# Three single PSUM banks for scores and three for maxima in a cross-attention, in place of two and two pairs

## What was changed

The six banks that scores and maxima use are dealt out anew. Scores go through three single banks in turn, and maxima through three single banks in place of two pairs. Each of the two matmuls of a unit signals by itself, and VectorE reduces each 512 columns by itself into `neg_spans`. The two halves of a row's maxima are joined once for each half tile, by one minimum of the negated values over 16 columns. The transpose of the maxima takes the next place of the same ring of three, and its copy counts as a release of that place; `span_place` and `turned_place` give the place of each matmul and each transpose in the ring.

```diff
+    RING = 3
+    SPANS = S // 512
...
-        ps_s = [psum(f"ps_s{i}", [P, 512]) for i in range(2)]
-        ps_max = [psum(f"ps_max{i}", [P, 2, 512]) for i in range(2)]
+        ps_s = [psum(f"ps_s{i}", [P, 512]) for i in range(RING)]
+        ps_max = [psum(f"ps_max{i}", [P, 512]) for i in range(RING)]
...
+        def turned_after(g):
+
+            return UNITS if g == 0 else min(UNITS + LEAD + 2 * (KB * g - 4), UNITS * NHALF)
+
+        def span_place(g, u, n):
+
+            return SPANS * (UNITS * g + u) + n + sum(turned_after(of) <= UNITS * g + u for of in range(NHALF))
+
+        def turned_place(g):
+
+            return SPANS * turned_after(g) + g
...
             def maximum(g, u):
-                dve.wait_ge(c_mm, UNITS * g + u + 1)
-                if u == 0:
-                    wait(dve, parts_set, g)
-                dve.tensor_reduce(neg_max[:, u:u + 1], ps_max[u % 2][:, :, :].rearrange("p t n -> p (t n)"),
-                                  AX.X, ALU.max, negate=True).then_inc(c_max, 1)
+                for n in range(SPANS):
+                    dve.wait_ge(c_mm, SPANS * (UNITS * g + u) + n + 1)
+                    if u == 0 and n == 0:
+                        wait(dve, neg_max_set, g)
+                    dve.tensor_reduce(neg_spans[:, n, u:u + 1], ps_max[span_place(g, u, n) % RING][:, :],
+                                      AX.X, ALU.max, negate=True).then_inc(max_free, 1)
 
             def parts_of_maxima(g):
-                dve.wait_ge(c_max, UNITS * g + UNITS)
+                dve.wait_ge(max_free, span_place(g, UNITS - 1, SPANS - 1) + 1)
+                wait(dve, parts_set, g)
+                dve.tensor_tensor(neg_max[:, :], neg_spans[:, 0, :], neg_spans[:, 1, :], ALU.min).then_inc(neg_max_set, 1)
+                dve.wait_ge(neg_max_set, g + 1)
...
             def maxima_by_rows(g):
...
-                dve.tensor_copy(max_t[:, :], ps_max[0][0:2 * UNITS, 0, 0:P]).then_inc(mt_evac, 1)
+                dve.tensor_copy(max_t[:, :], ps_max[turned_place(g) % RING][0:2 * UNITS, 0:P]).then_inc(max_free, 1)
...
                 for h in heads:
-                    wait(pe, exp_set, HT * n + h - 1)
-                    pe.matmul(ps_s[h % 2][:, :], ks[t % STACKS][0:ROWS, h, kb * P:(kb + 1) * P],
+                    wait(pe, exp_set, HT * n + h - RING + 1)
+                    pe.matmul(ps_s[(HT * n + h) % RING][:, :], ks[t % STACKS][0:ROWS, h, kb * P:(kb + 1) * P],
...
-                if u == (0 if g == 1 else 2):
-                    wait(pe, mt_evac, min(g, NHALF))
-                wait(pe, c_max, UNITS * g + u - 1)
                 q = slice(half * QH + qb * P, half * QH + (qb + 1) * P)
-                for n in range(2):
-                    i = pe.matmul(ps_max[u % 2][:, n, :], qs[t % STACKS][0:MAX_ROW, h, q],
-                                  ks[t % STACKS][0:MAX_ROW, h, n * 512:(n + 1) * 512], start=True, stop=True)
-                i.then_inc(c_mm, 1)
+                for n in range(SPANS):
+                    place = span_place(g, u, n)
+                    wait(pe, max_free, place - RING + 1)
+                    pe.matmul(ps_max[place % RING][:, :], qs[t % STACKS][0:MAX_ROW, h, q],
+                              ks[t % STACKS][0:MAX_ROW, h, n * 512:(n + 1) * 512], start=True, stop=True
+                              ).then_inc(c_mm, 1)
 
             def maxima_transposed(g):
                 pe.wait_ge(parts_set, g + 1)
-                if 0 < g < NHALF - 1:
-                    pe.wait_ge(c_max, UNITS * (g + 1) + 1)
-                pe.transpose(ps_max[0][:, 0, 0:P], max_parts[:, :, :].rearrange("p a u -> p (a u)"),
+                wait(pe, max_free, turned_place(g) - RING + 1)
+                pe.transpose(ps_max[turned_place(g) % RING][:, 0:P], max_parts[:, :, :].rearrange("p a u -> p (a u)"),
                              ident[:, :]).then_inc(mt_mm, 1)
```

More of the change, by code:

```diff
@@ L835, in cross_attention @@
         mval, neg_mval = sb("mval", [P, 1]), sb("neg_mval", [P, 1])
-        neg_max = sb("neg_max", [P, UNITS])
+        neg_spans, neg_max = sb("neg_spans", [P, SPANS, UNITS]), sb("neg_max", [P, UNITS])
         max_parts = sb("max_parts", [P, P // UNITS, UNITS])
@@ L854, in cross_attention @@
         pv_mm, pair_set, sum_mm = sem("pv_mm"), sem("pair_set"), sem("sum_mm")
-        c_mm, c_max = sem("c_mm"), sem("c_max")
+        c_mm, max_free, neg_max_set = sem("c_mm"), sem("max_free"), sem("neg_max_set")
         parts_hi_set, parts_set = sem("parts_hi_set"), sem("parts_set")
-        mt_mm, mt_evac = sem("mt_mm"), sem("mt_evac")
+        mt_mm = sem("mt_mm")
         m_stored, m_rows_in = sem("m_stored"), sem("m_rows_in")
@@ L919, in maximum_rows @@
                 t, half = divmod(g, 2)
-                sp.wait_ge(mt_evac, g + 1)
+                sp.wait_ge(max_free, turned_place(g) + 1)
                 wait(sp, m_rows_in, 16 * g)
@@ L1171, in transposed @@
                     act.activation(xnt[:, :, u * P:(u + 1) * P],
-                                   ps_max[u // 2 % 2][:, u % 2, :].rearrange("p (t n) -> p t n", t=KT), ACT.Copy
+                                   ps_max[u % RING][:, :].rearrange("p (t n) -> p t n", t=KT), ACT.Copy
                                    ).then_inc(xt_set, 1)
@@ L1189, in _ @@
                         wait(act, pair_set, n // 2 - 1)
-                        act.activation(pt[:, i % 4, h, :], ps_s[h % 2][:, :], ACT.Exp, scale=SCALE).then_inc(exp_set, 1)
+                        act.activation(pt[:, i % 4, h, :], ps_s[(HT * n + h) % RING][:, :], ACT.Exp, scale=SCALE).then_inc(exp_set, 1)
                         if h == HT // 2 - 1 and i == 1 and g:
@@ L1218, in transposes @@
                     pe.wait_ge(xn_set, u // TT + 1)
-                    wait(pe, xt_set, u - 3)
+                    wait(pe, xt_set, u - RING + 1)
                     for t in range(KT):
-                        i = pe.transpose(ps_max[u // 2 % 2][:, u % 2, t * P:(t + 1) * P],
+                        i = pe.transpose(ps_max[u % RING][:, t * P:(t + 1) * P],
                                          xin[:, u // TT, u % TT, t * P:(t + 1) * P], ident[:, :])
```

## What the kernel has to compute

```python
qh = proj(q, W_q, b_q)          # q is layernorm(x)
kh = proj(k, W_k, b_k)          # k and v are the context
vh = proj(v, W_v, b_v)
scores = jnp.einsum('bhqd,bhkd->bhqk', qh, kh) / jnp.sqrt(jnp.float32(D_K))
m = mask[:, None, None, :]
scores = jnp.where(m == 0, jnp.float32(NEG_INF), scores)
attn = jax.nn.softmax(scores, axis=-1)
context = jnp.einsum('bhqk,bhkd->bhqd', attn, vh)
```

## Where the time went without the edit

| | before |
|---|---|
| time, median of 3 runs | 1027.08 us |
| span of the profiled execution, slowest core (core 1) | 1027.9 us |
| spans of the 8 cores | 1013.7 to 1027.9 us |
| TensorE busy | 882.3 us (86%) |
| VectorE busy | 615.0 us (60%) |
| ScalarE busy | 357.0 us (35%) |
| GpSimd busy | 368.2 us (36%) |
| score matmuls of the loop, first and last start | 484.8 and 743.5 us |
| granted clock of TensorE, 480 to 500 us and 580 to 600 us | 1.00 |
| the same, 560 to 580 us, 600 to 620 us, 640 to 660 us | 0.74, 0.83, 0.81 |
| VectorE busy, 580 to 600 us and 600 to 620 us | 16.20 and 15.18 of 20 us |

### One profiled run, no edit

The page is one execution under the profiler, slowest core; times in us unless marked ns, Lnnn a source line. Parts: engine busy times, 40 slices in busy tenths (PEclk is TensorE's granted clock), DMA queues, the critical chain, the costliest instruction groups (busy, mean ns, idle before and its releaser), DMA issues. The chain is left out here.

```text
span 1027.9 us, 15783 instructions; the slowest of 8 cores (1013.7 to 1027.9 us)
## 1 busy us (share of the span) xinstructions
PE 882.3 (86%) x6220; PEld 542.1 (53%) x6220; DVE 615.0 (60%) x983; ACT 357.0 (35%) x624; POOL 368.2 (36%) x213
## 2 busy tenths in 40 slices
PE   4999997788888888989999897999827856999997
PEld 3777886555555434444444443443215644666664
DVE  6433202788888529275777676785134639987871
ACT  2232322334333202104655444555611232333331
POOL 3121112454545216403665355547624111222120
PEclk9999998799999989999999888999957987888899
DMA  8011003700100053705405106000049269999801
GB/s 209 32 62 41 21 1 75 235 3 33 33 23 23 33 143 112 195 0 147 102 2 119 27 2 134 12 12 12 11 109 339 98 226 339 346 336 349 337 1 41
DMA packets 32361, 112.41 MB, mean 109 GB/s; under 512 B 7520, under 2 KB 9952, under 8 KB 30240
## 3 DMA queue, kind: packets, MB, share of 16 engines
q1 hardware_dynamic: 32288, 111.40, 34.9%
HBM read 97.63 MB, written 13.76 MB: 108 GB/s over the span
## 5 line engine op out<-in xcount | busy, mean ns | idle before, releaser
L1072 DVE TENSOR_REDUCE c_neg_max<-c_ps_max 128x1 f32<-128x1024 f32 x128 | 150.3, 1217 | 66.4 <-PE c_ps_max L1257 65.3
L1190 ACT ACTIVATE c_pt<-c_ps_s 128x512 f32<-128x512 f32 x256 | 139.0, 595 | 115.2 <-PE c_ps_s L1233 105.1
L1012 POOL TENSOR_TENSOR c_pt_pair<-c_pt 128x2048 f32<-128x2048 f32 x32 | 146.1, 4571 | 67.8 <-ACT c_pt L1190 67.8
L1233 PE MATMUL c_ps_s<-c_qs,c_ks 100*128 100x512 f32 x256 | 97.9, 455 | 6.1 <-ACT c_pt L1190 6.1
L1257 PE MATMUL c_ps_max<-c_ks,c_qs 98*128 98x512 f32 x256 | 80.1, 436 | 19.3 <-DMA c_ks<-k_lo 11.0
L1233 PEld LDWEIGHTS c_ps_s<-c_qs,c_ks 100*128 100x128 f32 x256 | 46.0, 198 | 76.9 <-ACT c_pt L1190 52.5
L295 PE MATMUL t_bank<-t_xnt_hi,t_w_hi 128*128 128x512 f32 x192 | 77.7, 405 | 3.6 <-DVE kq L241 2.1
L295 PE MATMUL t_bank<-t_xnt_hi,t_w_lo 128*128 128x512 f32 x192 | 77.2, 402 | 0.0
L295 PE MATMUL t_bank<-t_xnt_lo,t_w_hi 128*128 128x512 f32 x192 | 77.2, 402 | 0.0
L1726 PE MATMUL f_bank<-xnt_hi,f_w_hi 128*128 128x512 f32 x128 | 62.3, 486 | 15.7 <-DVE f_w_lo L1641 15.7
L1276 PE MATMUL c_ps_ctx<-c_pt,c_vs 128*32 128x512 f32 x512 | 72.0, 636 | 0.0
(11 more groups left out here) (212 smaller groups left out, 1608.2 us busy)
## 6 DMA issues: line engine op xcount, KB each, us to landing
early<-in_tw SPq DMA_DIRECT2D x10, 3456.0 KB, 21.0
f_tw_s<-in_tw SPq DMA_DIRECT2D x6, 3456.0 KB, 22.2
t_stage<-in_wqkv SPq DMA_DIRECT2D x12, 512.0 KB, 3.3
c_ks<-k_hi SPq DMA_DIRECT2D x8, 512.0 KB, 8.6
c_qs<-q_hi SPq DMA_DIRECT2D x6, 512.0 KB, 9.9
t_xin<-in_x SPq DMA_DIRECT2D x4, 512.0 KB, 8.5
a_xs<-in_x SPq DMA_DIRECT2D x8, 256.0 KB, 2.7
a_wo_s<-in_wo SPq DMA_DIRECT2D x8, 256.0 KB, 7.2
```

The source lines that it names most:

```text
L1012: pool.tensor_tensor(pt_pair[:, n % 2, :, :], pt[:, (i - 1) % 4, :, :], pt[:, i % 4, :, :], ALU.add).then_inc(pair_set, 1)
L1072: dve.tensor_reduce(neg_max[:, u:u + 1], ps_max[u % 2][:, :, :].rearrange("p t n -> p (t n)"), AX.X, ALU.max, negate=True).then_inc(c_max, 1)
L1190: act.activation(pt[:, i % 4, h, :], ps_s[h % 2][:, :], ACT.Exp, scale=SCALE).then_inc(exp_set, 1)
L1233: pe.matmul(ps_s[h % 2][:, :], ks[t % STACKS][0:ROWS, h, kb * P:(kb + 1) * P], qs[t % STACKS][0:ROWS, h, half * QH:(half + 1) * QH], start ...
```

## On the chip

Slower: a run takes 1.5% more time than it did.

| | before | after |
|---|---|---|
| median, same chip | 1029.27 us (4 runs, 1025.82 to 1036.33) | 1044.20 us (4 runs, 1040.95 to 1046.25) |
| ratio | | 1.0146, 95% interval 1.0092 to 1.0200 |
| the same pair on a second chip | 1021.55 us (13 runs) | 1033.54 us (5 runs), ratio 1.0100, interval 1.0059 to 1.0142 |
| spans of the profiled execution | 1013.7 to 1027.9 us | 1021.5 to 1044.4 us |

The kernel became slower by about 1 to 1.5%.

A forecast was written before the change was run, and what follows sets the result against it. The prediction took TensorE to bound the attention loop. It summed 25 + 5 - 14 - 3 = 13 us more, giving 1040 us, range 1020 to 1060.

The forecast's parts named there:

- the bursts in the loop: Attention loop: the fourth maxima matmul waits for VectorE's first reduction, 0.65 us in 51 steps, three quarters at full clock: 25 us more.
- the third score bank: Score matmuls in the loop: about 0.12 us less a pair, 0.25 to 0.3 us a step, in 64 steps; about 14 us less.
- the transposes of maxima: After a transpose of maxima two matmuls may run ahead of its copy: some 3 us less in all.
- TensorE bounds the loop: Attention loop: matmuls run back to back, ScalarE and VectorE idle in every step; TensorE finding no free bank at full clock counts.
- Among the projections: Bursts of maxima matmuls among the projections: about 5 us more.
- VectorE's longer work: VectorE's reductions: 2 x 0.67 in place of 1.22 us a unit, 16 us more over 128 units, staying in idle time.

## Looking back

### Why the prediction was right in sign and size, and where its steps missed

The kernel went from 1029.27 to 1044.20 us, 14.9 us more, where 13 us were forecast, from 1027.08 to 1040. The direction and the main cost were right; the terms for the bursts in the loop, for the third score bank and for the transposes of maxima were mis-sized, and what was said to bound the loop was wrong.

- **The main cause: a burst of four matmuls on three banks.** Forecast: in each step the fourth maxima matmul waits until VectorE has reduced the first, 0.65 us, 25 us in all. Measured: from the start of the burst to the next score matmul 1.52 us in place of 0.93, so 0.59 us, and the common step grew from 3.10 to 3.64 us; over the loop the 36 common steps lost 14.7 us. The cause is shown from two sides. With the second half of the burst moved behind the next pair of scores, and nothing else changed, the kernel took 1015.26 us against 1033.54 us for the change on the same chip. With two score banks, four single maxima banks and the same split reductions the steps were again 3.10 and 3.96 us; the kernel took 1024.60 us, 0.989 of the kernel before on that chip, interval 0.969 to 1.009.
- **"TensorE bounds the loop" was wrong for the kernel before.** Its steps took 3.10 and 3.96 us with the four maxima matmuls and 3.10 and 3.96 us without them, near the end of the loop. So those matmuls were free: they ran in time in which TensorE would otherwise have waited for an exponential to free one of two score banks. For the steps without maxima that chain (score, exponential, score through two banks) is shown as the limit, as a third score bank shortens them to 2.61 and 3.47 us. With three score banks the maxima matmuls are no longer free: even with the burst cut in two the common step takes 3.18 us with them and 2.61 us without.
- **The third score bank was mis-sized: 5.4 us and not 14.** Forecast was 0.25 to 0.3 us in every step at full clock, as each of the two pairs of score matmuls was to end 0.12 us sooner. Measured was 0.49 us (3.10 to 2.61) in 11 full steps without maxima, and nothing in the steps with them: with two score banks and three maxima banks these took 3.64 us just as with three of each. In such a step the first pair took 0.57 us with two banks and with three, so that its 0.57 us was no wait for a bank, and the second took 0.60 and 0.55 us. The two waits do not add; during the wait for VectorE the exponentials catch up. Nor did the gain come out once most of that wait was gone: with three score banks and the burst cut in two the common step was 3.18 us, no shorter than the 3.10 us of the kernel before; 0.27 us of the wait were left there.
- **Among the projections 5 us were forecast, and 5.1 us came** (56.8 to 61.8 us from the first maxima matmul to the first score). A burst of six waits there as well; with four single banks the stretch took 55.7 and 55.8 us on the two cores that had a granted clock of 0.98 and 1.00 there.
- **A term that was missing:** the stretch ahead of it, in which x is transposed through the same banks, took 2.7 us more (60.6 to 63.4 us). In the traces the longest wait of its transposes for ScalarE's copy was 1.6 to 4.2 us before, over the eight cores, and 5.2 to 9.4 us after; with four single banks it was at most 5.3 us, and the stretch took 60.8 us. That fits one place fewer to run ahead in. But the stretch scatters by 8 us between cores, and with three banks and the same instructions there it took 62.3 and 61.4 us in two other profiles, so this stays an argument.
- **VectorE's longer work stayed in its idle time, as forecast,** and was half of what was forecast: 8.3 us more (150.3 to 158.6), not 16. The forecast added up two durations of a single reduction (0.67 us each); back to back they overlap a little, four in 2.48 us, 0.62 us each.
- **At the transposes of maxima 3 us were forecast, and 0.7 us came** (39.0 to 38.3 us in the eight steps about them). The four steps that wait for new keys won 3.7 us (30.8 to 27.1), which no term had. This is no merit of the change: a loop that is slower ahead of a load waits less for it, and with the burst cut in two, when the loop is fast again, the same four steps took 31.0 us.
- **The loop as a whole lost 3.9 us, where the forecast's terms make 8.** 36 common steps lost 14.7 us and not 36 x 0.54 = 19.4, because in the kernel before some of them were already longer than 3.10 or 3.96 us. Four, each soon after a transpose of maxima, took 4.3 to 5.9 us on cores whose granted clock there was 0.66 to 0.91, and 3.96 us on cores at 1.00, which makes 2.4 us in the mean of the cores. Five more, one at the start of each later half tile, took 4.3 us at a granted clock of 1.00, and the change brought them only to 4.50 us, which makes 1.8 us; the two are most of the 4.7 us between 19.4 and 14.7. Over the whole loop TensorE's granted clock was 0.94 before and 0.97 in the changed kernel, mean of the cores. Why it was higher, and what holds those five steps, was not tested.

By the mean of the cores' spans the change cost 12.3 us: 3.9 us in the loop (bursts against the third score bank and shorter waits for keys), 7.8 us in the projections and transposes ahead of it, and 0.7 us in all the rest; that the forecast's total was close is in part luck, as two misses cancelled: a gain of 14 us for the score bank that was 5.4 us, and a loss of 25 us for the bursts in the loop of which 14.7 us came in the 36 common steps.

### What to carry to other kernels

Before banks are dealt out anew, count the longest run of matmuls that the program order issues into one ring between two other jobs. A ring shorter than that run puts the reader's time on TensorE's path, even where the reader is idle a third of the time; and then, where no bank is left, the run can be cut in the program order: here that alone took 18.3 us off. To see whether an engine bounds a loop, compare the step with and without a part of its work: if the step stays the same, as in the kernel before with and without the maxima, the part was free and something else sets the pace.

### What the runs showed of the hardware

A VectorE operation of 16 columns from SBUF took 0.17 to 0.18 us here with GpSimd idle, and 2.79 us when GpSimd was adding pairs as it began; then it ended with GpSimd's addition. From the changed kernel's timeline, core 2:

```profile
614.21 4.58 POOL L1026 TENSOR_TENSOR c_pt_pair<-c_pt 128x2048 f32<-128x2048 f32 x1 [3.15 <-ACT c_pt L1208]
...
616.03 2.79 DVE L1093 TENSOR_TENSOR c_neg_max<-c_neg_spans 128x16 f32<-128x16 f32 x1
...
618.86 0.17 DVE L1096 CAST c_max_parts<-c_neg_max 128x16 fp32r<-128x16 f32 x1
619.07 0.18 DVE L1098 TENSOR_TENSOR c_max_parts<-c_neg_max,c_max_parts 128x16 fp32r<-128x16 f32 x1
...
619.90 0.50 PE L1274 MATMUL c_ps_max<-c_ks,c_qs 98*128 98x512 f32 x1 [1.45 <-DVE c_neg_spans L1087]
```

GpSimd's addition ends at 618.79 and VectorE's minimum at 618.82. In the kernel before the same delay fell on the cast (median 2.68 us), so the added minimum did not add the delay but took it over. On three banks it reaches TensorE: the fourth maxima matmul of that step waited 1.45 us, where a common step has 0.32. The reductions, which read PSUM, kept their 2.48 us for four with GpSimd at work. The Trainium skill, "SBUF — State Buffer", section "SBUF: two separate sides", says that VectorE and GpSimd share one pair of ports under an exclusive lock, held for a whole instruction, which a VectorE operation needs when it has two inputs in SBUF or runs in a mode of two ports. The trace agrees: the minimum, with two inputs in SBUF, took 2.79 us, and a later operation of the same size and with two inputs 0.18 us.

The granted clock over a stretch was not the same from run to run, nor from die to die, for the same instructions: from 428 to 480 us it was 0.79 to 0.81 on all cores in the first profile of the kernel with the cut burst, and 0.99 to 1.00 in that of the change. The stretch from the first maxima matmul to the first score, with the same instructions, took 72.2 and 61.8 us. In one execution of the kernel with two score banks and three maxima banks, cores 0 to 3, at 1.00, took 62.0 us for it, and cores 4 to 7, at 0.79 to 0.81, took 71.2 to 72.5 us. With ten times of the cut burst from 1029.79 to 1106.42 us, a single time on that chip could not place a kernel within 1%; step lengths from the trace could.
